# The feed-forward half of a graph transformer layer, rebuilt from a chain of blocks into one block

**Trace summary.** The page is one execution under the profiler, slowest core; times in us unless marked ns, Lnnn a source line. Parts: engine busy times, 40 slices in busy tenths (PEclk is TensorE's granted clock), DMA queues, the critical chain, the costliest instruction groups (busy, mean ns, idle before and its releaser), DMA issues. The chain is left out here.

```text
span 4137.8 us, 52576 instructions
## 1 busy us (share of the span) xinstructions
PE 3574.7 (86%) x19642; PEld 3100.4 (75%) x19642; DVE 1929.6 (47%) x3992; ACT 1096.5 (27%) x1787; POOL 1567.7 (38%) x1436
## 2 busy tenths in 40 slices
PE   4999999999999999898989999977788636899736
PEld 4778887788787888788888888966676536877536
DVE  5502311135555555354555555557767354224353
ACT  1213321211111111243333333333444210123110
POOL 0378885000000000577777777677677000000000
PEclk9999999999999999999999999999888766989857
DMA  3343445332222222655555555545545212111212
GB/s 113 101 118 88 104 115 155 110 103 85 82 85 82 85 84 83 164 164 167 166 166 168 161 169 165 166 127 172 151 137 132 76 51 93 50 35 45 71 39 90
DMA packets 272019, 467.25 MB, mean 113 GB/s; under 512 B 52436, under 2 KB 137747, under 8 KB 271641
## 3 DMA queue, kind: packets, MB, share of 16 engines
q1 hardware_dynamic: 202693, 314.75, 24.1%
q0 software_dynamic: 69072, 149.14, 14.2%
HBM read 296.90 MB, written 166.51 MB: 112 GB/s over the span
## 5 line engine op out<-in xcount | busy, mean ns | idle before, releaser
L143 PE MATMUL psum<-r_wh,turned_high 128*125 128x512 f32 (+1 forms) x4200 | 1450.0, 345 | 1.5 <-ACT ys L813 1.5
L144 PE MATMUL psum<-r_wl,turned_high 128*125 128x512 f32 (+1 forms) x4200 | 1430.7, 341 | 0.0
L146 PE MATMUL psum<-r_wh,turned_low 128*125 128x512 f32 (+1 forms) x4200 | 1428.3, 340 | 0.0
L143 PEld LDWEIGHTS psum<-r_wh,turned_high 128*125 128x125 f32 x4200 | 793.6, 189 | 101.3 <-ACT ys L813 1.8
L146 PEld LDWEIGHTS psum<-r_wh,turned_low 128*125 128x125 f32 x4200 | 792.0, 189 | 99.6
L144 PEld LDWEIGHTS psum<-r_wl,turned_high 128*125 128x125 f32 x4200 | 792.5, 189 | 98.2
L813 ACT ACTIVATE ys<-psum 125x512 f32<-125x512 f32 x510 | 304.7, 598 | 1651.5 <-PE psum L146 1621.4
L1217 DVE SCALAR_TENSOR_TENSOR yl<-yg,edge_weights,yh 128x512 fp32r<-128x512 f32 (+1 forms) x724 | 415.0, 614 | 439.9 <-ACT yh L784 439.7
L1086 POOL DMA_INDIRECT scratch_table<-records x330 | 431.9, 1309 | 257.9 <-DVE tile_of L1316 156.2
L784 ACT ACTIVATE yh<-yg,edge_weights 128x512 fp32r<-128x512 f32 (+1 forms) x724 | 396.8, 606 | 296.1 <-DMA yg<-scratch_ya,table 161.0
L971 PE MATMUL psum<-yh,sel 128*125 128x512 f32 (+1 forms) x724 | 267.1, 380 | 203.7 <-DVE yl L1217 102.0
(11 more groups left out here) (357 smaller groups left out, 4133.8 us busy)
## 6 DMA issues: line engine op xcount, KB each, us to landing
scratch_ya<-ys SPq DMA_DIRECT2D x340, 250.0 KB
r_raw<-in_L_gnn_W_rel SPq DMA_DIRECT2D x34, 1536.0 KB, 8.9
scratch_yb<-ys SPq DMA_DIRECT2D x170, 250.0 KB
r_raw<-in_L_gnn_W_rel SPq DMA_DIRECT2D x34, 768.0 KB, 7.5
g_bias<-scratch_count SPq DMA_DIRECT2D x20, 322.3 KB
edge_weights<-scratch_inv,table POOLq DMA_INDIRECT x362, 4.5
yg<-scratch_ya,table POOLq DMA_INDIRECT x362, 4.7
yg<-scratch_yb,table POOLq DMA_INDIRECT x362, 3.9
```

The costliest lines, as they stand in the source:

```text
L143: nc.tensor.matmul(o, lh, rh, start=start, stop=False)
L144: nc.tensor.matmul(o, lh, rl, start=False, stop=False)
L146: last = nc.tensor.matmul(o, ll, rh, start=False, stop=stop)
```

**Old kernel.**

| | before |
|---|---|
| time, median of 3 runs | 4134.38 us (4128.64 to 4137.68) |
| time of the profiled execution | 4139.56 us |
| its span | 4137.8 us |
| mean granted TensorE clock | 0.925 |
| PE busy | 3574.7 us (86%) |
| DVE busy | 1929.6 us (47%) |
| ACT busy | 1096.5 us (27%) |
| POOL busy | 1567.7 us (38%) |

**Task.**

```python
x = x + ffn(_layernorm(x))

def ffn(hidden_states, ...):
    normed = _ln(hidden_states, g1, b1)
    scores = sigmoid(einsum('bld,d->bl', normed, Wr) + br)
    k = max(1, int(round(0.15 * l)))                 # 188 of 1250 rows
    _, idx = top_k(-scores, k)
    attn_mask = zeros((b, l), bool).at[arange(b)[:, None], idx].set(True)
    q, kk, v = normed @ Wq + bq, normed @ Wk + bk, normed @ Wv + bv    # 12 heads of 64
    probs = softmax(einsum('blhd,bmhd->bhlm', q, kk) / sqrt(64))
    attn_out = einsum('bhlm,bmhd->blhd', probs, v) @ Wo + bo
    w = scores / (sum(scores, axis=1, keepdims=True) + 1e-06)
    pooled = einsum('bl,bld->bd', w, normed)
    mix_out = (normed + scores[..., None] * pooled[:, None, :]) @ Wm + bm
    h = hidden_states + where(attn_mask[..., None], attn_out, mix_out)
    n2 = _ln(h, g2, b2)
    return h + gelu(n2 @ W1 + bf1) @ W2 + bf2        # 768 -> 384 -> 768
```

**Change tried.** The blocks of the second half become one block. The two norms ahead of attention are folded into one scale and one shift per row on ScalarE; gain and shift follow on GpSimd. Weights Wv, Wm, Wq and Wk come in units of 256 columns through a ring of two raw buffers. The order is: value units, Wm units, first key unit loaded, selection, queries, pooled row, key units, attention. Scores and ranks are computed on VectorE beside the products; the store and reload of the scores and the ranks' store are issued by GpSimd. The sum over the rows weighted by the scores is an added 189th column of the selector product. Wm leaves attention, whose context product runs one unit later. The value bias is added to the context. The mixed rows and `x1` are reloaded and combined during attention. The second norm, the transposes and the first layer run interleaved, Gelu goes in place in PSUM, and GpSimd adds `x1`. The buffers of the block are laid out by hand in overlays (left out below). The diff, cut:

```diff
@@ -1446,383 +1447,674 @@
-    room.insert(0, allocate(top, side="right")("room1", [128, T * D]))
-    acc = room[0][0:NT, :].rearrange("p (t d) -> p t d", t=T)
-
-    hidden, nrm = gn, acc
-    norm_block("ln_h", hidden, lambda dve, link, t, m, r: link(
-        nc.vector.tensor_scalar(hidden[:, t, :], hidden[:, t, :], m, r, ALU.subtract, ALU.mult)), ready=row_mv)
...
-                link(nc.vector.scalar_tensor_tensor(xs[:, t, :], src[:, t, :], m, gain[:, :], ALU.subtract, ALU.mult))
-                link(nc.vector.scalar_tensor_tensor(xs[:, t, :], xs[:, t, :], r, shift[:, :], ALU.mult, ALU.add))
...
-    affine_norm("ln_1", hidden, nrm, a["L0_ffn_g1"], a["L0_ffn_b1"])
...
+    UW, US = 256, 3
...
+        UNIT = [("v", 0), ("v", 1), ("v", 2), ("m", 0), ("m", 1), ("m", 2), ("k", 0), ("q", 0), ("q", 1), ("q", 2),
+                ("p", 0), ("p", 1), ("p", 2), ("k", 1), ("k", 2)]
...
+                def load(u):
+                    kind, c = UNIT[u]
+                    if u >= 2:
+                        k0, c0 = UNIT[u - 2]
+                        if k0 in "vmk":
+                            sp.wait_ge(wlo, order[u - 2] + 1)
+                        elif k0 == "q":
+                            sp.wait_ge(qd, 2 * c0 + 2)
+                        else:
+                            sp.wait_ge(pw, c0 + 1)
+                    sp.dma_start(g[f"raw{u % 2}"][:, :, :], chunked(a[source[kind]])[:, :, c * UW:(c + 1) * UW]).then_inc(rl[u % 2], 16)
...
+                def affine(x, gain, shift, done):
+                    nc.gpsimd.tensor_tensor(x, x, gain, ALU.mult).then_inc(done, 1)
+                    pool.wait_ge(done, affine.n + 1)
+                    nc.gpsimd.tensor_tensor(x, x, shift, ALU.add).then_inc(done, 1)
+                    affine.n += 2
...
+                pool.wait_ge(smt, 32)
+                for t in range(T):
+                    pool.wait_ge(hat, t + 1)
+                    affine(nrm[:, t, :], small("gain"), small("shift"), aff)
+                pool.wait_ge(sc, 1)
+                pool.nop(nofuse=True)
+                nc.gpsimd.dma_start(by_tile(scr["score"]), g["score"][:, :]).then_inc(sd, 16)
+                pool.wait_ge(sd, 16)
+                pool.nop(nofuse=True)
+                nc.gpsimd.dma_start(g["srow"][:, :], spread(scr["score"], NT)).then_inc(sd, 16)
+                pool.wait_ge(rk, 1)
+                pool.nop(nofuse=True)
+                nc.gpsimd.dma_start(by_tile(scr["rank"]), g["rank"][:, :]).then_inc(rd, 16)
...
+                def add_x1(t):
+                    pool.wait_ge(otl[t % 3], 16 * (t // 3 + 1))
+                    pool.wait_ge(ha2, t + 1)
+                    nc.gpsimd.tensor_tensor(hf[:, t, :], hf[:, t, :], g[f"ot{t % 3}"][:, :], ALU.add).then_inc(oth, 1)
+
+                for t in range(T):
+                    pool.wait_ge(ha2, t + 1)
+                    affine(g[f"n2{t % 2}"][:, :], small("gain2"), small("shift2"), af2)
+                    if t in (5, 8):
+                        for n in range(t - 5, t - 2):
+                            add_x1(n)
+                for t in range(6, T):
+                    add_x1(t)
...
+                def hats(t):
+                    nc.scalar.activation(nrm[:, t, :], x1[:, t, :], ACT.Identity, bias=g["b1"][:, t:t + 1], scale=g["s1"][:, t:t + 1]).then_inc(hat, 1)
+
+                def high(t):
+                    act.wait_ge(tr, t + 1)
+                    nc.scalar.activation(part(hh, t), turned(t), ACT.Copy).then_inc(hi, 1)
...
+                for q, (u, j) in enumerate(rowg):
+                    s = order[u] % 2
+                    if u == 0:
+                        for t in (2 * j + 2, 2 * j + 3):
+                            if t < T:
+                                transposes(t)
+                    if j == 0:
+                        pe.wait_ge(wlo, order[u] + 1)
+                    claim(q)
+                    for i in range(2):
+                        t = 2 * j + i
+                        if u == 0:
+                            pe.wait_ge(lo, t + 1)
+                        cols = slice(t * NT, (t + 1) * NT)
+                        for k in range(KC):
+                            last = split_mm([psum[0:NT, bank(q), i * UW:(i + 1) * UW]], hh[:, k, cols], hl[:, k, cols],
+                                            [(g[f"wh{s}"][:, k, :], g[f"wl{s}"][:, k, :])], k == 0, k == KC - 1)
+                    last.then_inc(mm, 1)
...
-                for k in range(KC):
-                    for t in range(T):
-                        nc.tensor.matmul(psum[:, 0, k:k + 1], nrm[:, t, k * 128:(k + 1) * 128], score[:, t:t + 1],
-                                         start=(t == 0), stop=(t == T - 1))
-                for t in range(T):
-                    last = nc.tensor.matmul(psum[:, 0, KC:KC + 1], ones[0:NT, :], score[:, t:t + 1], start=(t == 0), stop=(t == T - 1))
-                last.then_inc(po, 1)
...
+                pe.wait_ge(sl, T + 1)
+                pe.wait_ge(lo, T)
...
+                        last = nc.tensor.matmul(psum[:, 4 + k % 2, 0:TOP + 1], nrm[:, t, k * 128:(k + 1) * 128], g["sel"][:, t, :],
...
+                for c in range(US):
+                    u = unit["q", c]
+                    pe.wait_ge(rl[u % 2], 16 * (u // 2 + 1))
+                    for i in range(2):
+                        o = 2 * c + i
+                        if o == 0:
+                            pe.wait_ge(nd, KC)
+                        if o >= 2:
+                            pe.wait_ge(qe, o - 1)
+                        for k in range(KC):
+                            last = nc.tensor.matmul(psum[:, 6 + o % 2, 0:TOP], g[f"raw{u % 2}"][:, k, i * 128:(i + 1) * 128], g["nselt"][:, k, :],
+                                                    start=(k == 0), stop=(k == KC - 1))
+                        last.then_inc(qd, 1)
+                for c in range(US):
+                    u = unit["p", c]
+                    pe.wait_ge(rl[u % 2], 16 * (u // 2 + 1))
+                    if c == 2:
+                        pe.wait_ge(pe_, 1)
                     for k in range(KC):
-                        last = nc.tensor.matmul(psum[:, 6 + o % 2, 0:TOP], wq[:, k, o * 128:(o + 1) * 128], nselt[:, k, :],
+                        last = nc.tensor.matmul(psum[0:NT, 4 + c % 2, 0:UW], g["ptb"][:, k, :], g[f"raw{u % 2}"][:, k, :],
                                                 start=(k == 0), stop=(k == KC - 1))
-                    last.then_inc(qd, 1)
-                pe.wait_ge(pd, 1)
-                pe.wait_ge(ldm, 16)
-                for k in range(KC):
-                    for h in range(2):
-                        last = nc.tensor.matmul(psum[0:NT, 2 + h, 0:HALF], ptb[:, k, :], wm[:, k, h * HALF:(h + 1) * HALF],
-                                                start=(k == 0), stop=(k == KC - 1))
-                last.then_inc(pw, 1)
...
                 scores(0)
                 for u in range(U):
                     if u + 1 < U:
                         scores(u + 1)
-                    mixing(u, 0)
-                    transposes(u, 0)
-                    mixing(u, 1)
-                    transposes(u, 1)
-                    mixing(u, 2)
...
+                    turn(u, 0)
+                    if u:
+                        context(u - 1)
+                    turn(u, 1)
+                context(U - 1)
...
+                for q in range(ROWS // 2, ROWS):
+                    u, j = rowg[q]
+                    n = q - ROWS // 2
+                    take_m(q)
+                    if j == 0:
+                        weights_low(order[u] + 1)
+                    if n < T:
+                        ranks(n)
...
+                def base_rows(t):
+
+                    m = g[f"mm{t % 2}"][:, :]
+                    dve.wait_ge(bml[t % 2], 16 * (t // 2 + 1))
+                    link(nc.vector.scalar_tensor_tensor(m, g["pooled_w"][:, :], g["score"][:, t:t + 1], m, ALU.mult, ALU.add))
+                    dve.wait_ge(hid, t + 1)
+                    nc.vector.scalar_tensor_tensor(hf[:, t, :], m, g["unrouted"][:, t:t + 1], g["xt0"][:, :], ALU.mult, ALU.add).then_inc(bse, 1)
...
-    with ExitStack() as ctx:
-        sb = allocate(ctx)
-        hh, hl = sb("n_high", [128, KC, N], F32R), sb("n_low", [128, KC, N], F32R)
-        bias = sb("mv_bias", [NT, D])
-        rows_block("wv_", nrm, hh, hl, a["L0_ffn_Wv"],
-                   lambda dve, link, t, rows: nc.vector.tensor_tensor(halves(v[:, t, :]), rows, halves(bias[:, :]), ALU.add),
-                   loads=[(bias[:, :], spread(a["L0_ffn_bv"], NT))])
-        cols_block("wk_", hh, hl, a["L0_ffn_Wk"], KC, a["L0_ffn_bk"],
-                   lambda o, cols, got, b: nc.scalar.activation(kt[:, o, cols], got, ACT.Identity, bias=b))
-        attention_block(hh, hl, bias)
...
+                    if u % 2 == 1 and u // 2 < T:
+                        base_rows(u // 2)
...
-    affine_norm("ln_2", hf, n2, a["L0_ffn_g2"], a["L0_ffn_b2"], row_mv)
...
```

(242 more changed lines are left out.)

644 lines of the change are left out of this document (303 added, 341 removed).

**Predicted.** The prediction took TensorE's idle time between closed blocks, and the half clock after it, as what could be won: savings of 70, 16, 5, 35 and 57, 183 us, less 25, about 158 saved, 3975 us (3925 to 4030).

**Effect.** Faster: a run takes 1.2% less time than it did.

| | before | after |
|---|---|---|
| time, median of 4 runs | 4136.03 us (4128.64 to 4139.21) | 4084.97 us (4077.03 to 4092.07) |
| ratio to before, with 95% interval | | 0.9879 (0.9856 to 0.9901) |
| span of the profiled execution | 4137.8 us | 4082.8 us |

A forecast was written before the change was run, and what follows sets the result against it.

The forecast's parts named there:

- attention without Wm takes about 155 us: Attention: 223 us with 206 busy; without 59 us of Wm matmuls 147 busy remain, about 155 with the softmax's waits.
- Wm outside attention costs 63 us and saves 59 in it; 5 us saved.: Attention: its 360 Wm matmuls are 59 us, Wm outside costs 63; with attention at about 155 us, 5 us saved.
- The strongest way to slower is half clock through attention, up to 110 us.: Attention: without Wm as filler TensorE falls to half clock, adding up to 110 us; slower side's chance 0.04.
- The second half of that rival: GpSimd at three times VectorE's pass adds 50 us more, giving about 4145 us; slower side's chance 0.04.
- Norms, router, value, Wm and key products: Stages ahead of attention: 70 us saved of 163 (norms, router), 16 of 137 (value, key products); Wm costs 63.
- Merge 58 us: Merge, 93 us with 46 busy: loads of Wo and the mixed rows go under attention; 35 us saved.
- Second norm and two layers 99 us: Last stage, 156 us with 78 busy: tiles flow into the first layer, bias and residual leave the tail; 57 saved.
- the 25 us that were kept in reserve: Whole second half: 25 us taken off the 183 saved, for stretches at half clock and queues in order that meet.

The follow-up runs named there:

- the burst: The kernel after with 54 float32r matmuls of 384 columns, results unused, added in the third, fourth and fifth unit of attention; 4073.53 us (one run).

**Why the prediction was wrong.**

The forecast was 3975 us (3925 to 4030); the kernel took 4084.97 us. The direction was right, the gain was 51 us instead of 158, and the miss of 110 us lies almost wholly in one step.

**The main cause.** The change takes the 360 dense Wm matmuls out of attention. What is left there, plain float32 scores, transposes and context products, never brings TensorE's clock back once a pause has cost it: in the kernel after, the granted clock is 0.50 (1.2 GHz) for the 222 us of attention, with TensorE shown busy for 217.63 of them. The number that shows it: with 54 dense matmuls in three early units of the 24 and a second buffer that removes a 1.8 us pause later on, and nothing else changed, the kernel took 4002.36 us, 83 us less, and attention ran for 94 us at 1.00 with no dense work in it. The Trainium skill, "TensorE: Matmul & The Clock Gate", section "Part 1: The HAM clock gate (the "warmup" mystery)", says that the throttled clock is the default and that activity of TensorE releases it. By that rule a stage with TensorE shown busy in 20.00 of 20.00 us should have risen; this case's trace shows that it did not, and the measurement decides: busy time as the profile records it does not tell whether the clock will rise.

**Step: "attention without Wm takes about 155 us".** This is the step that failed; it measured 259 us, 104 us more. The 155 came from the 206 busy us of the stage before, less 59 us for 360 matmuls at 0.163 us, which takes for granted that the rest would still run at the clock that those matmuls had brought. From its first score product to its last context product, attention took 271 us. Two things are in the excess. The clock: a unit takes 9.95 us at half clock and 5.2 us at full, and with the burst and the second buffer the kernel was 83 us faster. And a wait: VectorE waits 36.5 us for Wo ahead of the second unit; with that wait removed and the clock kept, the time went from 4002.36 to 3967.6 us, 35 us. Together they are 118 us. With both mended, attention took 153 us from its first score product to its last context product, 54 useless matmuls included: the 155 us was right for a stage at full clock without that wait, and wrong for the kernel that was built.

**"Wm outside attention costs 63 us and saves 59 in it; 5 us saved."** The 59 us were not there to be saved. With Wm, its loads and its evictions taken out of the kernel before and nothing put in their place, that kernel got slower, 4201.72 against 4139.99 us: with the product the clock rises from 0.57 to 1.00 as the first Wm matmuls run, and without it the clock stayed at 0.50. The product had paid for itself in its old place.

**"The strongest way to slower is half clock through attention, up to 110 us."** The half clock is what happened, and the step named it. Its chance was wrong: the whole slower side was given 0.04, and the range ended at 4030 us, though 3975 + 110 = 4085 us is what half clock alone gives by the prediction's own numbers. That this is the time measured is luck in part: the clock by itself was worth 83 us, and the rest came from the wait for Wo, which has no term there. The second half of that rival, GpSimd at three times VectorE's pass, did not come, and its sum was added wrongly: 3975 + 110 + 50 is 4135 us, not 4145. The row that showed the kernel before at 0.50 and 65 matmuls in 20 us, right where the stage begins, was read as a passing state; it was the state of attention without Wm, which ends only when Wm begins.

**"Norms, router, value, Wm and key products": forecast 277 us, measured 291.** Mechanism right, 14 us short. GpSimd's two passes per tile took 2.12 and 2.26 us on average in this norm and 1.81 and 2.00 us in the second (estimated at twice VectorE's 1.02 us), and the first of them waited 11.4 us for the shift row, which the sum left out. The Trainium skill, "GPSIMD Engine Reference", section "3.1 Elementwise — side-by-side cycle accounting", puts a float32 add of two tensors on GpSimd at 1.96 times VectorE's time. VectorE's adds of two such tiles took 0.95 us here, so this trace shows 1.9 times for the fastest group and 2.4 for the slowest: it agrees with the page at its lower end.

**"Merge 58 us": measured 48.** Right in direction and 10 us better: the loads went under attention, and TensorE waits for none in this stage. **"Second norm and two layers 99 us": measured 123.** The first layer is fed by GpSimd, which makes three passes per tile of 1.81 to 2.00 us (gain, shift and the addition of x1) and is busy for 55.8 of 81 us; TensorE waits 22.1 us for it, and the clock of that stage is 0.72. With the merge these come to 14 + 24 - 10 = 28 us, about the 25 us that were kept in reserve, so they do not explain the miss. But the reserve was kept for stretches at half clock and queues that meet, the two things that cost 118 us; that it covers the other terms is luck.

**What stays open.** Which property of the attention matmuls keeps them from lifting the clock (64 or 94 rows, 64 to 416 columns, plain float32) was not separated. Falls to 0.50 were seen in attention behind pauses of 1.76, 2.17 and 3.05 us, and none without a pause ahead of it; but a pause of 2.17 us with dense matmuls on both sides of it did not bring the clock down. What else a fall needs was not separated, and the shortest pause that does it was not sought. The new kernel with its Wm products left in attention was not run either.

**What to carry to other kernels.**

Before moving a dense product out of a stage of small float32 matmuls, ask what the stage's granted clock is just before that product begins: if it is 0.50 there and 1.00 after, the product carries the clock and its matmul time isn't a saving. Where it must go, spend a few dense matmuls early in the stage (54 of them and a second buffer for one reload were worth 83 us here), and double-buffer every reload whose lateness can stop that stage. Do not make the first steps of a stage wait for a load that only its end needs, and do not issue such a load ahead of one that the first steps need. To enter the stage without any pause of TensorE may serve as well as the burst; no run here shows it.

**What the hardware showed that was not expected.**

- TensorE can be shown busy for 211.80 of 212 us at a granted clock of 0.50, in float32 matmuls of 64 to 125 rows. The same work, entered at 1.00, stays at 1.00 for 94 us.
- With 18 float32r matmuls of 128 x 384 per unit mixed into the same attention work, the clock went from 0.50 to 1.00 within about 5 us; 396 useless ones in the stage made the kernel 30 us faster (4054.77 against 4084.97 us).
- Behind a pause of 1.76 us amid plain attention the clock was at 0.50, where the stage then stayed for the remaining 150 us and more. A pause of 2.17 us between dense matmuls left it at 1.00.
- With the wait for Wo taken out alone, a small reload (375 KB) issued behind Wo (2304 KB), W1 (1152 KB) and two loads of 375 KB made its consumer wait 25.8 us.
